# In the joined node stage, one of two partial-sum products moves from TensorE to GpSimd, and ScalarE asks for x earlier

## The edit

For each of the first 97 buckets GpSimd now waits for the two partial sums and adds them in place (128x64 fp32), and TensorE brings in that one sum by one identity product, after a wait on GpSimd's add. GpSimd's turn is put into another order: `add_bias` goes last, `split_y` comes forward. In ScalarE's turn `root` and the request for x (`load_x`) move from the middle and the end to just after `copy_y`.

```diff
+            def join_sums(one):
+                e, _, slot, turn, _ = one
+                if isinstance(e, int) and e >= NBK - 1:
+                    return
+                pool.wait_ge(parts_in[slot], 16 * turn + 16)
+                pool.sem_inc(x_seen, 1)
+                both = before_rest[slot]
+                nc.gpsimd.tensor_tensor(both[:, 0:F], both[:, 0:F], both[:, F:2 * F], ALU.add).then_inc(parts_added, 1)
...
             def stage(at, k):                                  # GpSimd
-                ones = [entry(at, k, off) if buckets else None for off in (4, 5, 6, 7)]
-                for one in ones[0:2]:
+                lows = [entry(at, k, off) if buckets else None for off in (4, 5, 6, 7)]
+                sums = [entry(at, k, off) if buckets else None for off in (2, 3, 4, 5)]
+                for one in lows[0:2]:
                     if one:
                         put_low(one)
+                if at[-2]:
+                    split_y(*at[-2][:2])
+                for one in sums[0:2]:
+                    if one:
+                        join_sums(one)
+                for one in lows[2:4]:
+                    if one:
+                        put_low(one)
+                for one in sums[2:4]:
+                    if one:
+                        join_sums(one)
                 if at[1]:
                     add_bias(*at[1])
-                if ones[2]:
-                    put_low(ones[2])
-                if at[-2]:
-                    split_y(*at[-2][:2])
-                if ones[3]:
-                    put_low(ones[3])
...
                 if not rest:                                   # TensorE, add_bucket
-                    pe.wait_ge(parts_in[slot], 16 * turn + 16)
-                    for h in range(2):
-                        mm = pe.matmul(out[:, 0:F], m.ident[:, :], before_rest[slot][:, F * h:F * h + F], start=False,
-                                       stop=(h == 1), skip_group_check=True)
+                    pe.wait_ge(parts_added, e + 1)
+                    mm = pe.matmul(out[:, 0:F], m.ident[:, :], before_rest[slot][:, 0:F], start=False, stop=True,
+                                   skip_group_check=True)
...
                     copy_y(at[-2][0])                          # ScalarE, stage
+                if at[0]:
+                    root(*at[0][:2])
+                    if at[2]:
+                        act.wait_ge(res_done, ready(at[0][0], 1))
+                        load_x(*at[2][:2])
                 if at[1]:
                     abs_relu(at[1][0])
                 if at[-1]:
                     copy_x(at[-1][0])
-                if at[0]:
-                    root(*at[0][:2])
                 if at[1]:
                     exp_ln(at[1][0])
                 if at[-1]:
                     scale_y(*at[-1])
                     high_part(*at[-1])
-                if at[0] and at[2]:
-                    act.wait_ge(res_done, ready(at[0][0], 1))
-                    load_x(*at[2][:2])
```

More of the change, by code:

```diff
@@ L1758, in node_update @@
             sem("low_bits"), sem("node_hots"), sem("bucket_summed"), sem("agg_done"), sem("node_table"))
+        parts_added = sem("earlier_sums_added")
         x_in = [sem("x_loaded0"), sem("x_loaded1")]
@@ L1896, in stage @@
             def stage(at, k):
-                ones = [entry(at, k, off) if buckets else None for off in (4, 5, 6, 7)]
-                for one in ones[0:2]:
+                lows = [entry(at, k, off) if buckets else None for off in (4, 5, 6, 7)]
+                sums = [entry(at, k, off) if buckets else None for off in (2, 3, 4, 5)]
+                for one in lows[0:2]:
                     if one:
                         put_low(one)
+                if at[-2]:
[9 more added lines that the diff above has]
+                        join_sums(one)
                 if at[1]:
                     add_bias(*at[1])
-                if ones[2]:
-                    put_low(ones[2])
-                if at[-2]:
-                    split_y(*at[-2][:2])
-                if ones[3]:
-                    put_low(ones[3])
             pool.sem_inc(y_low, 1)
-            staged_nodes(pool, 21, [6, 13], stage)
+            staged_nodes(pool, 21, [6, 7, 13, 14], stage)
         @block.gpsimd
```

## The computation

```python
agg = jax.ops.segment_sum(h[idx_j] * Wij, idx_i, num_segments=n_atoms)   # 64 features
out = ssp(agg @ w_o1 + b_o1) @ w_o2 + b_o2
x   = _layernorm(x + out)
...
xw  = x @ W                                   # second layer, before its own gather and sum
```

## Where the time went without the edit

| | |
|---|---|
| measured time, median of 3 | 6958.0 us (6957.01 to 6960.03) |
| time of the profiled execution | 6958.35 us |
| its span | 6956.6 us |
| PE busy | 5689.5 us (82%) |
| DVE busy | 5305.0 us (76%) |
| POOL busy | 4915.4 us (71%) |
| ACT busy | 3557.0 us (51%) |
| DMA, mean over the span | 98 GB/s |

### Its profile

How to read it: one execution, slowest core, us unless ns; L and a number is a source line. 1 busy time by engine, 2 the same in 40 slices (tenths; PEclk the granted TensorE clock), 3 DMA queues, 4 the chain that set the end, 5 groups by cost and what they waited for, 6 DMA issues and landing times. The chain is left out here.

```text
span 6956.6 us, 153293 instructions
## 1 busy us (share of the span) xinstructions
PE 5689.5 (82%) x42491; PEld 4106.8 (59%) x42491; DVE 5305.0 (76%) x14341; ACT 3557.0 (51%) x5610; POOL 4915.4 (71%) x5024
## 2 busy tenths in 40 slices
PE   7777778777788777777777777686999999999995
PEld 6555555555555555555555555575666666666664
DVE  7777777767777888888888888665777777777776
ACT  2555555555555555555555555343444444444444
POOL 3577777777777777777777777534777777777775
PEclk6666665666656788888777788797999999999997
DMA  4222222122121344443333343576222222222224
GB/s 132 79 86 84 86 86 83 56 57 57 56 57 57 114 122 119 121 121 114 95 98 104 108 118 114 187 261 190 77 75 75 75 74 75 76 75 75 75 75 136
DMA packets 520801, 683.26 MB, mean 98 GB/s; under 512 B 240863, under 2 KB 386319, under 8 KB 519282
## 3 DMA queue, kind: packets, MB, share of 16 engines
q1 hardware_dynamic: 307436, 347.66, 17.6%
q0 software_dynamic: 176768, 311.96, 15.1%
q10 hardware_dynamic: 36340, 21.10, 1.1%
HBM read 447.99 MB, written 232.24 MB: 98 GB/s over the span
## 5 line engine op out<-in xcount | busy, mean ns | idle before, releaser
L1604 POOL DMA_INDIRECT msg_tab<-big x3224 | 3175.8, 985 | 1066.3 <-issue 1047.8
L2386 POOL DMA_INDIRECT big<-y_parts,big x1520 | 1488.4, 979 | 551.8 <-issue 493.3
L2471 ACT CAST big<-ps 128x980 bf16<-128x980 f32 x852 | 830.7, 975 | 1136.2 <-PE ps L2415 1128.4
L2524 DVE TENSOR_SCALAR big<-big,dstF 128x441 bf16<-128x441 f16 (+1 forms) x3408 | 1033.2, 335 | 307.6 <-PE ps L2415 305.3
L2430 PE MATMUL ps<-big 128*128 128x384 bf16 x6958 | 1266.7, 325 | 0.0
L1324 ACT CAST big<-ps 128x512 bf16<-128x512 f32 x403 | 236.0, 586 | 1553.9 <-DMA msg_tab<-big 1548.1
L2430 PEld LDWEIGHTS ps<-big 128*128 128x128 bf16 x6958 | 620.1, 97 | 366.3
L1132 PE MATMUL ps<-big 2*128 2x512 bf16 x806 | 324.8, 493 | 581.6 <-ACT big L1308 581.5
L1140 PE MATMUL ps<-big 128*128 128x128 f32 x3224 | 693.1, 384 | 9.3 <-DVE big L1383 1.6
L1140 PEld LDWEIGHTS ps<-big 128*128 128x128 f32 x3224 | 625.4, 288 | 20.0 <-ACT big L1319 17.0
L1419 DVE TENSOR_REDUCE big<-big 128x8 f32<-128x784 f32 x403 | 628.2, 1559 | 0.0
(11 more groups left out here) (294 smaller groups left out, 10764.4 us busy)
## 6 DMA issues: line engine op xcount, KB each, us to landing
big<-msg_tab SPq DMA_DIRECT2D x158, 630.5 KB, 5.2
big<-in_edge_attr SPq DMA_DIRECT2D x403, 128.0 KB
msg_tab<-big POOLq DMA_INDIRECT x3224
big<-msg_tab SPq DMA_DIRECT2D x61, 485.0 KB, 4.5
msg_tab<-big SPq DMA_DIRECT2D x97, 291.0 KB
big<-msg_tab SPq DMA_DIRECT2D x36, 727.5 KB, 7.3
big<-y_parts,big POOLq DMA_INDIRECT x1520
big<-h_parts SPq DMA_DIRECT2D x403, 48.0 KB
```

Source lines behind the costliest of these rows:

```text
L1604: nc.gpsimd.indirect_dma_start(out=m.msg_tab[:, :], out_offset=bass.IndirectOffsetOnAxis(ap=sidx[s][:, j:j + 1], axis=0), in_=row[s][:, j, ...
L2386: nc.gpsimd.indirect_dma_start(out=m.grow[s][:, 3 * D * j:3 * D * j + 3 * D], out_offset=None, in_=m.y_parts[:, :], in_offset=bass.Indirec ...
L2471: nc.scalar.copy(m.cnt[h][:, :, SLOTS * i:SLOTS * i + SLOTS].rearrange("p h (a w) -> p h a w", a=2), ps_cnt[i % 2][:, :, 0:SIDE * HALF].re ...
L2524: last = nc.vector.tensor_scalar(hot_cols(i, t), m.iota_half[:, 0:width_m[t]], 512.0 * h, m.dstF[:, bass.ds(at, 1)], ALU.add, ALU.is_equal)
```

## Timing with the edit

Change in run time: -0.87%.

The kernel after takes 6896.44 us (median of 5 runs, 6892.08 to 6908.32) against 6959.07 us before (5 runs, 6957.01 to 6970.77): a ratio of 0.9913, 95% interval 0.9902 to 0.9923, or 62.6 us less. The prediction of 6912 us, 6892 to 6938, held the time; it expected 46 us.

What follows compares the result with a forecast made beforehand. TensorE was taken to bound the joined stage: 29 us of products and 32 us of waiting gave a ceiling of about 61 us. Less 15 us for transfers and late bucket rows: about 46 us, 6912 us, between 6892 and 6938.

Steps and rivals of the forecast that it cites:

- The chain that the prediction read from the waits: Joined stage: GpSimd stands 107.3 us for x, so its first subtraction, ScalarE's later copies and then TensorE are late.
- most of the 32 us should go: TensorE's 32.1 us wait for ScalarE's copy at L2053 mostly ends with x asked for earlier and the bias behind the split.
- sets the pace: Joined stage, 4500 to 4750 us: TensorE is busy for 216.3 us, nearly all the rest one 32.1 us wait.
- 29 us over 97 buckets, all on TensorE's path: Half of the identity products go: two passes, 0.30 us a bucket, off TensorE's work in the joined stage.
- priced at 0.3 to 0.4 us: Each of four short adds a batch on GpSimd, by its 306 ns small copies; busy 92 of 250 us, so they fit.
- the limit behind the gain: Transfers (195 us of the window) meet TensorE's remaining 195 us, and bucket rows come late: 15 us off the ceiling.
- ceiling of 61 us: Most the change could save: halved identity products, 29 us, plus TensorE's wait for ScalarE's copy, 32 us.
- The way to the other side: GpSimd's loads, split and adds become the slowest loop; TensorE waits some 3 us more in 25 batches, near 6985 us; slower 0.07.

## Afterwards

### Why the prediction was right, and where its sum was wrong

**What made the kernel faster: x is asked for earlier.** x is the block of node features that GpSimd adds a bias to for the residual, once a batch. With ScalarE's `root` and request for x moved up, and nothing else changed, the joined stage fell from 354.8 to 300.0 us; the whole change has 299.1. GpSimd's wait for x fell from 107.3 us in 250 to 2.2 us in 200. The chain that the prediction read from the waits was right: GpSimd stands for x, so its first subtraction of the split (of y into three bf16 parts) is late, ScalarE's cast waits for that, and ScalarE's later copy is late for TensorE. So were direction and range.

The chain is in fact a loop, because ScalarE asks for the next x only at the end of the turn that the late split has held up. One turn of before (start, us, instruction; L2039 is the request for x, L1880 the bias, L1891 the subtraction, L2107 the cast):

```profile
4603.38 0.41 ACTq L2039 DMA_DIRECT2D big<-in_x  x1
...
4609.18 2.05 POOL L1880 TENSOR_TENSOR big<-big 128x512 f32<-128x512 f32 x1 [4.03 <-DMA big<-in_x]
...
4611.33 1.15 POOL L1891 TENSOR_TENSOR big<-big 128x512 f32<-128x512 f32 x1
...
4612.52 0.62 ACT L2107 CAST big<-big 128x512 bf16<-128x512 f32 x1 [4.32 <-POOL big L1891]
...
4618.96 0.39 ACTq L2039 DMA_DIRECT2D big<-in_x  x1
...
4621.91 1.27 POOL L1880 TENSOR_TENSOR big<-big 128x512 f32<-128x512 f32 x1 [6.76 <-DMA big<-in_x]
```

From one request to the next it is 15.6 us here, and 6.4 us of that lie between the cast and the request. With the request moved up it leaves 1.4 us behind the cast:

```profile
4596.51 0.62 ACT L2107 CAST big<-big 128x512 bf16<-128x512 f32 x1 [0.47 <-POOL big L1891]
...
4597.90 0.39 ACTq L2039 DMA_DIRECT2D big<-in_x  x1
```

`root`, 0.4 us, stands ahead of the request in both orders, so by these rows it is the request's move that shortens the loop; that is argued, for a run with `root` alone was not made.

**Right: "most of the 32 us should go". Mis-sized: what comes with it.** The prediction counted only TensorE's waiting for ScalarE's copy, and only in 250 us. Of its 32.1 us there 12.6 stay in 200 us of the whole change, and 2.0 with the earlier request alone. These rows are the whole stage of before and of the kernel with the earlier request alone: stretch, span, busy us of PE, PEld, DVE, ACT and POOL, clock, share of the transfers, GB/s, and below each TensorE's wait for that copy (total, times, longest).

```profile
4442.20:4797.00 354.80, 298.10 (x2480) 265.71 (x2481) 225.01 (x571) 161.13 (x364) 123.14 (x171) 0.91 0.76 257
PE ps L1970 <- ACT big L2053: 44.9, 14, 5.2
...
4436.10:4736.10 300.00, 281.75 (x2478) 250.94 (x2479) 249.08 (x571) 164.12 (x364) 139.32 (x171) 0.96 0.90 304
PE ps L1970 <- ACT big L2053: 8.4, 8, 2.6
```

So 36.5 us of the wait went and, with the same products, 16.4 us of TensorE's busy time; 15.2 of the 16.4 are the bucket products (133.4 to 125.8 us) and the products with the second layer's weights W (36.1 to 28.5 us). Some matmuls behind a wait were slow. Two groups of W products in the timeline of before, the first without a wait, the second after one of 3.38 us:

```profile
4600.60 1.11 PE L1970 MATMUL ps<-big 128*128 128x128 f32 x8
...
4615.32 2.08 PE L1970 MATMUL ps<-big 128*128 128x128 f32 x8 [3.38 <-ACT big L2053]
...
4617.18 1.80 PE L1931 MATMUL ps<-big 128*128 128x192 bf16 x13
...
4619.24 1.25 PE L1931 MATMUL ps<-big 128*128 128x192 bf16 x13
```

Eight products take 1.11 us at a granted clock of 1.00 (2.4 GHz), and 2.08 us at 0.50 (1.2 GHz) after the wait; the bucket behind them takes 1.80 us instead of 1.25. Over the stage the mean clock rose from 0.91 to 0.96. In this pair the waiting of TensorE cost nearly half as much again as its own length: 16.4 beside 36.5 us.

**Wrong: TensorE "sets the pace", and "29 us over 97 buckets, all on TensorE's path".** Before the change the loop through x set the pace. With the old orders the adds and the single product take 355.2 us of stage against 354.8: TensorE has less work and waits 36.9 us in 250 for the adds, which stand behind GpSimd's wait for x. With the new orders, two products and no adds take 301.0 us, the whole change 299.1. The size was off too. Between those two kernels with the new orders TensorE's busy time over the stage went from 281.1 to 263.2 us: 17.9 us, not 29, and it brought 1.9 us at most. (An add on GpSimd, priced at 0.3 to 0.4 us, took 0.43 on average.)

**Wrong: the limit behind the gain.** The prediction let the transfers, at a share of 0.78, meet TensorE, and took 15 us off for that and for bucket rows that come late. The transfers did reach 0.97, but they were not the floor: with a fifth of the bytes gone the stage fell from 299.1 to 294.1 us only, and with half of VectorE's one-hot compares gone and all the bytes left it fell to 287.4 us, at a share of 1.00. After the change VectorE is the limit: in 200 us it is busy for 189.8 and waits 1.8 us for other engines. The prediction did not price VectorE at all, which had been busy for 158 of 250 us. With two products TensorE is at 198 of 200 us, so the change moved the limit from TensorE to VectorE at the same place. The product's gain is there but hidden: with half the compares and the shorter loads in both kernels, adds and one product are worth 15.3 us against two products.

It is not the adds that made VectorE's work longer. Over the stage its 571 instructions took 225.0 us before, 227.6 with the adds alone and 249.1 with the earlier request alone. Both orders without the adds, and then the whole change, show:

```profile
4434.60:4735.60 301.00, 281.05 (x2478) 249.98 (x2479) 263.73 (x571) 163.93 (x364) 141.81 (x171) 0.96 0.90 303
...
4445.80:4744.90 299.10, 263.19 (x2284) 230.35 (x2285) 262.55 (x571) 164.26 (x364) 170.12 (x268) 0.95 0.90 305
```

So in these traces GpSimd's new order cost VectorE 14.6 us (249.1 to 263.7) and gave the stage nothing (300.0 to 301.0). Whether the earlier request and the adds, with GpSimd's old order, would be faster than the whole change was not tried.

The forecast of 46 us came near the measured 62.6, and its ceiling of 61 us nearer still, because errors of opposite sign met: products that paid next to nothing, and a request that was worth more than the wait it ended. That part is luck.

**The way to the other side**, TensorE waiting for the adds in every batch, did not happen: with both orders changed it waits for them only at the stage's start, 3.6 us in 2 waits, the longest 3.1 us. Its price did not add up either: 3 us in each of 25 batches on top of 6958 us is 7033 us, not 6985.

### What to carry to other kernels

Before an engine's work is moved, look for the wait that ends last, where it starts, and whether it closes a loop: a transfer asked for a few microseconds earlier in each batch gave 54.8 us, while half of one group of matmuls, 17.9 us of TensorE's time, gave next to nothing while another engine was at its end. When a long wait goes, price every engine against the new, shorter turn, with the lengths that its instructions have when the others run beside it; and count a TensorE wait with the slow matmuls behind it. Try each reordering by itself: one of the two here only made another engine's work longer. A transfer share near 1 is no proof of a floor: relieve it alone and look.

### What the runs showed of the hardware that was not expected

Some of VectorE's instructions grow when one of GpSimd's runs at the same time. The compare of 1664 elements per partition took 1080 ns on average before and 1414 ns after. The amount of GpSimd's work does not decide it: with the adds put in and the old orders kept, GpSimd is busy for 113 of 250 us and the compare takes 1113 ns; with the earlier request alone it is busy for 107 of 200 us, without an add, and the compare takes 1359 ns. The timeline of after, first VectorE and then GpSimd (start, us, instruction):

```profile
4599.83 1.90 DVE L2189 TENSOR_TENSOR big<-big 128x1664 bf16<-128x1664 bf16 x1
...
4602.52 1.08 DVE L2189 TENSOR_TENSOR big<-big 128x1664 bf16<-128x1664 bf16 x1
...
4603.79 1.94 DVE L2189 TENSOR_TENSOR big<-big 128x1664 bf16<-128x1664 bf16 x1
```

```profile
4599.51 1.27 POOL L1890 TENSOR_TENSOR big<-big 128x512 f32<-128x512 f32 x1
...
4603.62 1.16 POOL L1901 TENSOR_TENSOR big<-big 128x512 f32<-128x512 f32 x1
```

The compare at 4602.52 takes 1.08 us; no long instruction of GpSimd runs beside it. The one at 4599.83 begins while GpSimd's bias runs, until 4600.78, and ends 0.95 us after that; the one at 4603.79 likewise ends 0.95 us after GpSimd's subtraction (4604.78 to 4605.73). Each looks as if it had stood until GpSimd was done and then run. If so, the profile counts the standing as busy time, and a VectorE that is 95% busy is partly a VectorE that is held. The Trainium skill, page SBUF — State Buffer, section "Who interferes with whom", says that a VectorE instruction with two SBUF inputs contends with a GpSimd instruction that reads SBUF, and that the port pair they share is an exclusive lock; these rows agree, the later instruction ending 0.95 us after the earlier one.

GpSimd pays too: its 128x64 add took 428 ns on average after the change; two of them at 4608.17 us took 0.59 us together, and two at 4620.25 us took 1.50 us.
